# Criss-cross attention: late value projections, row exponentials loaded into the column weights' room, q read in place

## The chip, the core and the metric

The kernel runs on one core of one Trainium2 chip. The core has a matrix engine (TensorE, called PE in the profile; its weight loads are listed as PEld), three elementwise engines (VectorE or DVE, ScalarE or ACT, GpSimd or POOL), and queues through which SyncE (SP) and ScalarE issue DMA transfers. Each engine works through its own list of instructions in order; semaphores tie the lists together. The metric is the device time of one whole execution in microseconds, as the median over runs.

## The reference

The input `x` has 8 images of 512 channels by 96 by 96 pixels in fp32. For each image, 1x1 convolutions give `q` and `k` (64 channels each) and `v` (512 channels). Every pixel attends to the 96 pixels of its row and the 96 of its column, with one softmax over both:

```
e_row = einsum('ncyx,ncyi->niyx', q, k)
e_col = einsum('ncyx,ncix->niyx', q, k)     # diagonal set to -1e30
attn  = softmax(concat([e_row, e_col], axis=1), axis=1)
out   = einsum('niyx,ncyi->ncyx', a_row, v) + einsum('niyx,ncix->ncyx', a_col, v)
return gamma * out + x
```

## The kernel before

**Tiles.** An image is cut into `NB` = 24 blocks of 4 pixel rows (`BL` = 384 pixels), 512 channels into `CH` = 4 chunks of 128, and a block into `GR` = 3 groups of 128 pixels. Numbers that need more than 16 bits are split into a high and a low fp16 half, so a projection is three matmuls (high by high, high by low, low by high).

**Order.** Image 0 is projected first (`project(0, b, ...)` for 24 blocks). Then a hardware loop over `m` = 1 to 7 does `weights(m - 1)`, and after it the 24 blocks of image m with the output steps of image m - 1 spread among them. After the loop come `weights(7)` and the steps of image 7 by themselves. The order is written out by hand for each engine; each has its own `project`, `step` and `weights`.

**A block (`project`).** PE projects q and k (`project_qk`, L827, 12 matmuls of 384 columns), ScalarE keeps them in `qk_all` (q in partitions 0 to 63, k in 64 to 127, pixels in row order). Then come the values: `project_v` for the block's 3 groups, each 4 chunks of 3 matmuls of 512 columns (L836), so 36 matmuls a block. ScalarE takes the high half of each group (`value_hi`, L487), VectorE the low half (`value_lo`, L637), and SP stores both to DRAM (`store_v`, L275). PE makes the row energies (`row_energies`, L850: four fp32 matmuls, 64 partitions by 96 columns), VectorE their maxima, ScalarE their exponentials, and SP stores those to `row_exp_dram` (L280).

**A step.** For one chunk of channels (g) and 4 columns or 4 rows of pixels, SP loads values (`load_v`, L288), PE multiplies them by the weights (L873, 12 matmuls of 96 columns). A column step is kept in `kept`; a row step is added to it by VectorE (L654), GpSimd adds the residual x (L426), which SP has loaded into `res` (L297), and SP stores the output (L301). A chunk has 24 column steps and 24 row steps. They are dealt out to the blocks: two blocks of 12 column steps, then four blocks of 6 row steps, for each chunk. The last two blocks of an image, 22 and 23, hold the last 12 row steps of the last chunk of the image before.

**The weights.** `weights(k)` has four stages.

1. Column energies, 24 pieces i of 4 columns. GpSimd copies the columns of q and k out of `qk_all` with a stride of 96 elements into `qk_col` (L398; two buffers, which share their memory with the `v_slot` buffers). VectorE copies the k half from partitions 64 to 127 down to 0 to 63 into `k_col` (L691; two buffers). PE puts the diagonal into a PSUM bank (L899) and adds four fp32 matmuls of 64 partitions by 96 columns (L903), with q as the weights that are loaded. VectorE takes the maxima (L704), and the exponentials go to `col_exp`, which is the memory of `kept`: for even i by ScalarE alone (L529), for odd i by VectorE's subtraction (L710) and ScalarE (L536), with sums on VectorE (L695).
2. Statistics: the maxima and sums of rows and columns are joined in a chain of small instructions (L729 to L758).
3. Column weights, 24 pieces: GpSimd multiplies `col_exp` in place (L404), PE transposes the piece (L921), ScalarE and VectorE write the fp16 halves `colw_hi` (L543) and `colw_lo` (L766).
4. Row weights, 24 pieces: SP loads the row exponentials back from DRAM into `row_st`, which has two buffers (L341); piece i waits until GpSimd has used piece i - 2. GpSimd multiplies (L415) into `row_weight`, two buffers in `res`, PE transposes (L937), and ScalarE and VectorE write `roww_hi` (L549) and `roww_lo` (L778).

In the last two stages VectorE and ScalarE also prepare the first block of the next image (L612, L460, L630). After the row weights block 0 of the next image starts with `project_qk`.

Of the kernel before, what the change touches and what calls it, by code (L numbers as in the profile page):

```python
# [5 lines left out]
F32 = mybir.dt.float32  # L6
# [7 lines left out]
P = 128  # L14
# [19 lines left out]
COL_SLOTS = 2  # L34
ROW_SLOTS = 4
STEPS = 2 * NB
PER_IMAGE = CH * STEPS
# [13 lines left out]
def quarters(steps):  # L51

    n = len(steps)
    cuts = [(q * n + 3) // 4 for q in range(5)]
    if not steps[0][2]:
        cuts = [0, 0, n // 4, 5 * n // 8, n] if steps[0][3] == 0 else [0, n // 4, n // 2, 3 * n // 4, n]
    return [steps[cuts[q]:cuts[q + 1]] for q in range(4)]


# [6 lines left out]
def criss_cross(nc, x, wqkT, bqk, wvT, bv, gamma, out):  # L68
    ctx = ExitStack()
    with ctx:  # L70
# [3 lines left out]
        def sem(name):  # L74
            return ctx.enter_context(nc.semaphore(name))
# [57 lines left out]
                  for i in range(VR)]  # L133
        qk_col = [nc.alloc_sbuf_tensor_at(f"qk_col{i}", [P, BL], F32, offset=V_IN + i * BL * 4) for i in range(2)]
        k_col = [nc.alloc_sbuf_tensor_at(f"k_col{i}", [CQ, BL], F32, offset=V_IN + (2 + i) * BL * 4)
                 for i in range(2)]

        col_exp = kept[0:S, :]
        kept_by_col = kept[:, :].rearrange("p (y x) -> p x y", x=S)
        row_weight = [res[0:S, i, :] for i in range(2)]  # L140
        g_row = res[0:1, 2, 0:S].rearrange("p (b l) -> p b l", l=L)
# [56 lines left out]

        s_colqk = sem("qk_column_ready")
        s_kcol = sem("k_column_ready")  # L200
# [17 lines left out]
        s_cwlo = sem("colw_lo_ready")  # L218
        s_rin = [sem(f"row_exp_loaded{i}") for i in range(2)]
        s_rw = sem("row_weight_ready")  # L220
# [16 lines left out]
        def alone(eng):  # L237

            eng.sem_inc(s_passed, 1)
# [21 lines left out]
        def _(sp):  # L261
# [59 lines left out]
            def project(m, b, parts):  # L321

                if b > 0:
                    store_row_exp(m, b - 1)
                for q, part in enumerate(parts):
                    for s in part:
                        step(*s)
                    if q > 0:
                        store_v(m, b, q - 1)
                if b == NB - 1:  # L330
                    store_row_exp(m, b)

# [36 lines left out]
        def _(pool):  # L369
# [16 lines left out]

            qk_by_col = qk_all[:, :].rearrange("p (y x) -> p x y", x=S)

            def weights(k):
                pool.wait_ge(s_qkev, k * (2 * NB) + 2 * NB)  # L390
                alone(pool)
                pool.wait_ge(s_bmm, k * PER_IMAGE + SEED)
                alone(pool)
                for i in range(NB):
# [12 lines left out]
                for i in range(2):  # L407
                    pool.wait_ge(s_ost[i], k * (16 * CH * NB // RR) + 16 * SEED)
                    alone(pool)
                for i in range(NB):  # L410
                    pool.wait_ge(s_rin[i % 2], k * (8 * NB) + (i // 2 + 1) * 16)
                    alone(pool)
                    if i >= 2:
                        pool.wait_ge(s_rwT, k * NB + (i - 1))
                    pool.tensor_tensor(row_weight[i % 2].rearrange("p (l n) -> p l n", l=L),  # L415
                                       row_st[:, i % 2, :].rearrange("p (l n) -> p l n", l=L),
                                       row_factor[:, i * L:(i + 1) * L].unsqueeze(2).to_broadcast([S, L, S]),
                                       ALU.mult).then_inc(s_rw, 1)
# [21 lines left out]
        def _(act):  # L440
# [22 lines left out]
            def keep_qk(m, b):  # L463
                act.wait_ge(s_qk, m * NB + (b + 1))
                if b == 0:
                    ge(act, s_colqk, m * NB)
                act.activation(qk_all[:, b * BL:(b + 1) * BL], qk_ps, ACT.Identity, scale=sc_tab[:, b, 2:3],
# [5 lines left out]
            def row_exps(m, b):  # L473
                act.wait_ge(s_nmr, m * NB + (b + 1))
                ge(act, s_rst[b % 2], m * (8 * NB) + (b // 2) * 16)
                if b < 2:
                    ge(act, s_rw, m * NB)
                for r in range(L):
# [20 lines left out]
            def project(m, b, parts):  # L499
# [5 lines left out]
                for q, part in enumerate(parts):  # L505
                    within = [s for s in part if not s[2] and q > 0]
                    for s in within:
                        step(*s)
                    if q > 0:
                        value_hi(m, b, q - 1)  # L510
# [57 lines left out]
        def _(dve):  # L568
# [95 lines left out]
            def project(m, b, parts):  # L664
# [4 lines left out]
                for q, part in enumerate(parts):  # L669
# [3 lines left out]
                    if q == 3 and b + 2 < NB:  # L673
                        block_amax(m, b + 2)
                    if q > 0:
                        value_lo(m, b, q - 1)
# [9 lines left out]
            def weights(k, more):  # L686
                def column_k(i):
                    if i >= 2:
                        dve.wait_ge(s_ec, k * NB + (i - 1))
                    dve.wait_ge(s_colqk, k * NB + (i + 1))  # L690
                    dve.tensor_copy(k_col[i % 2][:, :], qk_col[i % 2][CQ:P, :]).then_inc(s_kcol, 1)  # L691

                def column_sum(i):
# [4 lines left out]

                column_k(0)
                for i in range(NB):  # L700
                    if i + 1 < NB:
                        column_k(i + 1)
                    dve.wait_ge(s_ec, k * NB + (i + 1))
# [98 lines left out]
        def _(pe):  # L802
# [19 lines left out]
            def project_qk(m, b):  # L822
# [6 lines left out]
                last.then_inc(s_qk, 1)  # L829

            def project_v(m, b, j, within):

                ge(pe, s_vlo, m * (NB * GR) + (b * GR + j - 1))
                for c in range(CH):
                    for i, (v, w) in enumerate(((xh, wv_hi), (xh, wv_lo), (xl, wv_hi))):
                        last = pe.matmul(v_ps[(b * GR + j) % 2], v[:, b % 2, c, j * P:(j + 1) * P], w[:, c, :],  # L836
                                         start=c == 0 and i == 0, stop=c == CH - 1 and i == 2)
                    if c == CH - 1:
                        last.then_inc(s_v, 1)
                    for s in within[c * len(within) // CH:(c + 1) * len(within) // CH]:  # L840
                        step(*s)
# [50 lines left out]
            def weights(k, more):  # L892
                pe.wait_ge(s_rexp, k * NB + NB)
                pe.wait_ge(s_out, k * (CH * NB) + SEED)
                for i in range(NB):
                    if i >= 4:
                        pe.wait_ge(s_cexp, k * NB + (i - 3))
# [31 lines left out]
                for i in range(NB):  # L929
# [5 lines left out]
                    for r in range(L):  # L935
                        line = slice(r * S, (r + 1) * S)
                        last = pe.transpose(e_ps[i % 4][:, line], row_weight[i % 2][:, line], ident[0:S, 0:S])  # L937
                    last.then_inc(s_rwT, 1)
# [40 lines left out]
```

## Time and profile before

| | |
|---|---|
| runs, us | 4442.51, 4449.99, 4461.28; median 4449.99 |
| the profiled execution, us | 4445.73, of which the span from first to last instruction is 4443.9 |
| mean granted TensorE clock | 0.848 of full speed |
| busy share of the span | PE 87%, PEld 56%, DVE 58%, ACT 42%, POOL 30% |
| DMA | 971.31 MB, mean 219 GB/s |

The busy share of PE is modelled from the pipelined matmuls and doesn't mean that PE works at its peak rate. A window row of the profile gives the length of a stretch, the busy time of each engine in it with the number of its instructions, the granted TensorE clock (1.00 is the level of 2.4 GHz, 0.50 that of 1.2 GHz), the busy share of the DMA engines and what they moved in GB/s.

### The profile page before, as it was taken

What the parts mean: (1) busy time and instruction counts of PE and PEld (TensorE: products, weight loads), DVE (VectorE), ACT (ScalarE), POOL (GpSimd) and SP (SyncE); (2) the same over time, 40 slices, a digit from 0 to 9 for tenths busy, and PEclk for the clock granted to TensorE, in tenths of its full rate; (3) what the DMA queues carried; (4) which work ended last, traced back from release to release, by engine and by line L of the source; (5) the groups of instructions that cost most, each with busy time, mean ns of one, the idle gap of its engine ahead of it and who ended that gap; (6) DMA issues with size and microseconds to landing.
All of it is one profiled execution on the core that took longest, in us unless ns stands there. A gap on an engine that the chain in (4) does not pass through costs nothing.

```text
span 4443.9 us, 101687 instructions
## 1 busy us (share of the span) xinstructions
PE 3845.2 (87%) x33072; PEld 2494.2 (56%) x33072; DVE 2583.5 (58%) x4191; ACT 1878.1 (42%) x4339; POOL 1337.3 (30%) x1359
## 2 busy tenths in 40 slices
PE   7997999979998799987999789987989979998666
PEld 3455555655555555565555555555555655556565
DVE  4555656655566566665566656555656656666433
ACT  3544444444444444444444444444444444444221
POOL 0004222432234322242222522224222332224424
PEclk9985999769996799968999599995999869997555
DMA  4542888638894499836899279981889638994589
GB/s 127 155 121 68 275 278 278 193 112 268 275 287 156 142 279 291 273 108 187 282 286 283 71 237 290 287 251 44 277 274 288 209 94 275 283 289 144 169 249 287
DMA packets 1064983, 971.31 MB, mean 219 GB/s; under 512 B 68048, under 2 KB 990160, under 8 KB 1064400
## 3 DMA queue, kind: packets, MB, share of 16 engines
q1 hardware_dynamic: 963024, 813.17, 59.4%
q10 hardware_dynamic: 101376, 151.01, 10.7%
q8 instruction: 288, 4.72, 0.4%
q14 instruction: 295, 2.42, 0.2%
HBM read 633.61 MB, written 330.30 MB: 217 GB/s over the span
## 4 chain that ended last, share of the span: by engine, by line
PE 29%; DMA 24%; DVE 12%; issue 11%; SPq 9%; POOL 8%; ACT 7%; POOLq 0%; ACTq 0%; DVEq 0%
DMA res<-in_x 11%; PE bank L836 10%; PE bank L873 8%; PE bank L903 7%; DMA v_slot<-v_dram 7%; DMA row_st<-row_exp_dram 4%; DVE xl L630 4%; POOL kept L404 3%; SPq L301 2%; POOL kept L426 2%; DVE v_st L637 2%; ACT row_st L480 2%; DMA out<-kept 2%; DVE x_amax L612 2%; PE bank L899 2%
## 5 line engine op out<-in xcount | busy, mean ns | idle before, releaser
L426 POOL TENSOR_TENSOR kept<-res,kept 128x384 f32<-128x384 f32 x768 | 860.7, 1125 | 2326.3 <-DMA res<-in_x 1668.7
L836 PE MATMUL bank<-wv_hi,xh 128*128 128x512 f16 x2304 | 890.4, 386 | 0.0
L836 PE MATMUL bank<-wv_lo,xh 128*128 128x512 f16 x2304 | 885.2, 384 | 0.0
L836 PE MATMUL bank<-wv_hi,xl 128*128 128x512 f16 x2304 | 884.4, 384 | 0.0
L637 DVE SCALAR_TENSOR_TENSOR v_st<-bank,v_st 128x512 f16<-128x512 f32 x576 | 395.2, 686 | 769.7 <-ACT v_st L487 768.7
L873 PE MATMUL bank<-colw_hi,v_slot 96*128 96x96 f16 x6144 | 550.9, 217 | 154.0 <-ACT kept L496 99.3
L873 PE MATMUL bank<-roww_hi,v_slot 96*128 96x96 f16 x6144 | 537.8, 215 | 136.1 <-DMA v_slot<-v_dram 112.8
L873 PEld LDWEIGHTS bank<-colw_hi,v_slot 96*128 96x128 f16 x6144 | 470.1, 104 | 277.1 <-ACT kept L496 140.3
L660 DVE TENSOR_SCALAR kept<-bank,u_col,gbv 128x384 f32<-128x384 f32 x384 | 348.8, 929 | 472.6 <-PE bank L873 343.7
L487 ACT ACTIVATE v_st<-bank 128x512 f16<-128x512 f32 x576 | 347.4, 603 | 643.8 <-PE bank L836 641.1
L496 ACT ACTIVATE kept<-bank,gbv,u_col 128x384 f32<-128x384 f32 x384 | 372.5, 999 | 498.7 <-PE bank L873 280.9
L873 PEld LDWEIGHTS bank<-roww_hi,v_slot 96*128 96x128 f16 x6144 | 450.8, 102 | 197.8 <-issue 74.7
L654 DVE SCALAR_TENSOR_TENSOR kept<-bank,u_row,kept 128x384 f32<-128x384 f32 x768 | 453.6, 609 | 153.8 <-PE bank L873 147.7
L480 ACT ACTIVATE row_st<-bank,stats 96x96 f32<-96x96 f32 x768 | 248.4, 330 | 594.3 <-DVE stats L644 594.3
L873 PE MATMUL bank<-colw_lo,v_slot 96*128 96x96 f16 x3072 | 489.8, 216 | 0.0
L873 PE MATMUL bank<-roww_lo,v_slot 96*128 96x96 f16 x3072 | 478.3, 215 | 0.0
L630 DVE SCALAR_TENSOR_TENSOR xl<-x_ring,sc_tab,xh 128x1536 f16<-128x1536 f32 x192 | 388.3, 2022 | 1.6 <-ACT xh L460 1.6
L836 PEld LDWEIGHTS bank<-wv_hi,xl 128*128 128x128 f16 x2304 | 226.8, 98 | 283.4 <-issue 16.5
L460 ACT ACTIVATE xh<-x_ring,sc_tab 128x1536 f16<-128x1536 f32 x192 | 302.4, 1575 | 179.2 <-DVE sc_tab L626 179.2
L873 PEld LDWEIGHTS bank<-colw_lo,v_slot 96*128 96x128 f16 x3072 | 319.7, 104 | 55.6 <-issue 6.3
L612 DVE TENSOR_REDUCE x_amax<-x_ring 128x1 f32<-128x1536 f32 x192 | 333.1, 1735 | 5.2 <-DMA x_ring<-in_x 5.2
L836 PEld LDWEIGHTS bank<-wv_hi,xh 128*128 128x128 f16 x2304 | 228.0, 99 | 170.9 <-issue 7.9
(115 smaller groups left out, 5477.9 us busy)
## 6 DMA issues: line engine op xcount, KB each, us to landing
v_slot<-v_dram SPq DMA_DIRECT2D x1536, 192.0 KB, 4.2
x_ring<-in_x ACTq DMA_DIRECT2D x192, 768.0 KB, 7.1
v_dram<-v_st SPq DMA_DIRECT2D x576, 256.0 KB, 4.6
res<-in_x SPq DMA_DIRECT2D x768, 192.0 KB, 5.0
out<-kept SPq DMA_DIRECT2D x768, 192.0 KB, 5.0
row_exp_dram<-row_st SPq DMA_DIRECT2D x192, 144.0 KB, 4.7
row_st<-row_exp_dram SPq DMA_DIRECT2D x192, 144.0 KB, 2.1
x_ring<-in_wvT SPq DMA_DIRECT2D x1, 1024.0 KB, 5.7
```

Of the source, the lines that this page charges most:

```text
L426: pool.tensor_tensor(kept[:, j * BL:(j + 1) * BL], res[:, j % RR, :], kept[:, j * BL:(j + 1) * BL], ALU.add).then_inc(s_out, 1)
L480: last = act.activation(row_st[:, b % 2, r * S:(r + 1) * S], er_ps[:, r * S:(r + 1) * S], ACT.Exp, bias=row_nmax[:, at:at + 1], accum_out= ...
L487: act.activation(v_st[:, j, :, 0, :], v_ps[(b * GR + j) % 2].rearrange("p (g c) -> p g c", g=CH), ACT.Copy, scale=1.0 / P_SCALE).then_inc( ...
L496: act.activation(kept_by_col[:, j * L:(j + 1) * L, :], b_ps[j % 3].rearrange("p (l n) -> p l n", l=L), ACT.Identity, scale=u_col[:, 0:1], ...
L612: dve.tensor_reduce(x_amax[:, b % 2:b % 2 + 1], x_ring[:, b % XR, :], AX.X, ALU.max, apply_absolute_value=True).then_inc(s_amax, 1)
L630: dve.scalar_tensor_tensor(out=xl[:, b % 2, :, :].rearrange("p c n -> p (c n)"), in0=x_ring[:, b % XR, :], scalar=sc_tab[:, b, 0:1], in1=x ...
L637: dve.scalar_tensor_tensor(out=v_st[:, j, :, 1, :], in0=v_ps[(b * GR + j) % 2].rearrange("p (g c) -> p g c", g=CH), scalar=1.0 / P_SCALE, ...
L654: dve.scalar_tensor_tensor(out=kept[:, at], in0=b_ps[j % 3], scalar=u_row[:, j:j + 1], in1=kept[:, at], op0=ALU.mult, op1=ALU.add).then_in ...
L660: dve.tensor_scalar(kept_by_col[:, j * L:(j + 1) * L, :], b_ps[j % 3].rearrange("p (l n) -> p l n", l=L), u_col[:, 0:1], gbv[:, g:g + 1], ...
L836: last = pe.matmul(v_ps[(b * GR + j) % 2], v[:, b % 2, c, j * P:(j + 1) * P], w[:, c, :], start=c == 0 and i == 0, stop=c == CH - 1 and i ...
L873: last = pe.matmul(b_ps[j % 3][:, r * S:(r + 1) * S], v[:, r, half, :], a[:, j * L + r, :], start=i == 0, stop=i == 2)
L903: last = pe.matmul(e_ps[i % 4][:, line], qk_col[i % 2][0:CQ, line], k_col[i % 2][:, line], start=False, stop=r == L - 1)
```

## The change

1. `LATE` = 2. The values of an image's blocks 22 and 23 (6 groups, 24 chunks, 72 matmuls) are no longer projected in those blocks. `late_values(i)` deals their chunks out to the pieces of the column energies in `weights`: four chunks (12 matmuls) ahead of piece 0, one chunk (3 matmuls) ahead of each of the pieces 1 to 20. `late_group(i)` says which group is then complete (at pieces 0, 4, 8, 12, 16, 20); ahead of that piece ScalarE and VectorE take its halves, and SP, at the head of its `weights`, stores it. PE's waits for the row exponentials and for the last output of the image before now stand behind the first 12 matmuls.
2. The row exponentials are loaded into `col_exp`, into the room of piece i of the column weights, as soon as PE has transposed that piece; 12 semaphores (`RX`) in place of 2. GpSimd multiplies them in place, PE transposes from there. `row_weight` goes, and with it GpSimd's wait for PE's transpose.
3. PE reads q for the column energies in place from `qk_all`, with a stride of 96 elements (384 bytes), as loaded weights. GpSimd copies only k, from partitions 64 to 127 straight to 0 to 63, into four `k_col` buffers (`KC`). VectorE's copy goes.

The core of the diff:

```diff
+def late_values(i):
+    for at in range(CH) if i == 0 else range(i + CH - 1, i + CH):
+        if at < LATE * GR * CH:
+            yield NB - LATE + at // CH // GR, at // CH % GR, at % CH
+def late_group(i):
+    return [(b, j) for b, j, c in late_values(i) if c == CH - 1]
...
 # sync, project(m, b, parts)
-                    if q > 0:
+                    if q > 0 and b < NB - LATE:
                         store_v(m, b, q - 1)
 # sync, weights(k)
                 def load_row_exp(i):
-                    if i >= 2:
-                        sp.wait_ge(s_rw, k * NB + (i - 1))
-                    sp.dma_start(row_st[:, i % 2, :], row_exp_dram[k, :, i, :]).then_inc(s_rin[i % 2], 16)
-                load_row_exp(0)
-                load_row_exp(1)
+                    if i >= RX:
+                        sp.wait_ge(s_rw, k * NB + (i - RX + 1))
+                        alone(sp)
+                    sp.wait_ge(s_cwT, k * NB + (i + 1))
+                    sp.dma_start(col_exp[:, i * BL:(i + 1) * BL], row_exp_dram[k, :, i, :])\
+                        .then_inc(s_rin[i % RX], 16)
+                for i in range(NB):
+                    for b, j in late_group(i):
+                        store_v(k, b, j)
...
                 for j in range(VR):
                     load_v(k, 0, False, j)
-                for i in range(2, NB):
+                for i in range(NB):
                     load_row_exp(i)
 # gpsimd, weights(k)
+                pool.wait_ge(s_out, k * (CH * NB) + SEED)
                 for i in range(NB):
-                    if i >= 2:
-                        pool.wait_ge(s_ec, k * NB + (i - 1))
+                    if i >= KC:
+                        pool.wait_ge(s_ec, k * NB + (i - KC + 1))
-                    pool.tensor_copy(qk_col[i % 2][:, :].rearrange("p (l y) -> p l y", l=L),
-                                     qk_by_col[:, i * L:(i + 1) * L, :]).then_inc(s_colqk, 1)
+                    pool.tensor_copy(k_col[i % KC][:, :].rearrange("p (l y) -> p l y", l=L),
+                                     k_by_col[:, i * L:(i + 1) * L, :]).then_inc(s_kcol, 1)
...
-                    if i >= 2:
-                        pool.wait_ge(s_rwT, k * NB + (i - 1))
-                    pool.tensor_tensor(row_weight[i % 2]..., row_st[:, i % 2, :]...,
+                    pool.wait_ge(s_rin[i % RX], k * (16 * NB // RX) + (i // RX + 1) * 16)
+                    pool.tensor_tensor(part, part,        # part = piece i of col_exp
 # scalar and vector, weights(k, ...), ahead of piece i
+                    for b, j in late_group(i):
+                        value_hi(k, b, j)                 # vector: value_lo(k, b, j)
 # tensor, weights(k, more)
-                pe.wait_ge(s_rexp, k * NB + NB)
-                pe.wait_ge(s_out, k * (CH * NB) + SEED)
                 for i in range(NB):
+                    for b, j, c in late_values(i):
+                        values(k, b, j, c)
+                    if i == 0:
+                        pe.wait_ge(s_rexp, k * NB + NB)
+                        pe.wait_ge(s_out, k * (CH * NB) + SEED)
...
-                        last = pe.matmul(e_ps[i % 4][:, line], qk_col[i % 2][0:CQ, line], k_col[i % 2][:, line],
+                        last = pe.matmul(e_ps[i % 4][:, line], q_by_col[:, i * L + r, :], k_col[i % KC][:, line],
                                          start=False, stop=r == L - 1)
```

## Rows read from the trace of the kernel before

**Rows 1.** Windows: stages between image 1's last block and image 2's first.
```profile
core 0: us, PE busy (x) PEld busy (x) DVE busy (x) ACT busy (x) POOL busy (x), PEclk, DMA share, GB/s
834.60:841.10 6.50, 0.02 (x2) 0.01 (x1) 2.08 (x4) 1.38 (x8) 2.57 (x3) 0.61 0.78 220
841.10:890.80 49.70, 48.23 (x216) 36.13 (x216) 34.00 (x70) 22.66 (x108) 18.18 (x22) 0.50 0.12 39
916.40:956.30 39.90, 20.93 (x102) 13.96 (x101) 15.77 (x27) 13.65 (x27) 20.89 (x25) 0.50 0.28 82
```
**Rows 2.** Lines of GpSimd, whole span: busy, mean ns of one, idle before and its releaser.
```profile
L415 POOL TENSOR_TENSOR res<-row_st,res 96x384 f32<-96x384 f32 x192 | 165.6, 867 | 150.3 <-DMA row_st<-row_exp_dram 147.6
L398 POOL COPY qk_col<-qk_all 128x384 f32<-128x384 f32 x192 | 158.0, 825 | 536.9 <-ACT k_low L470 297.4 <-PE bank L903 225.6 <-issue 13.9
```
**Rows 3.** Timeline of the column weights on POOL, then the chain within the row weights.
```profile
897.57 18.86 POOL L404 TENSOR_TENSOR kept<-kept,res 96x384 f32<-96x384 f32 x24 [11.27 <-DVE res L758]
...
917.38 2.09 DMA row_st<-row_exp_dram
```
**Rows 4.** Timeline of PE (start us, us, what): values, row energies, image 1's first column energies.
```profile
832.55 0.38 PE L836 MATMUL bank<-wv_lo,xh 128*128 128x512 f16 x1
832.77 0.38 PE L836 MATMUL bank<-wv_hi,xl 128*128 128x512 f16 x1
833.08 0.92 PE L850 MATMUL bank<-k_low,qk_all 64*96 64x96 f32 x8
...
841.10 0.55 PE L899 MATMUL bank<-neg_diag,ident_bf 96*96 96x384 bf16 x1 [6.48 <-DVE k_col L691]
841.58 1.59 PE L903 MATMUL bank<-k_col,qk_col 64*96 64x96 f32 x8
843.10 0.55 PE L899 MATMUL bank<-neg_diag,ident_bf 96*96 96x384 bf16 x1
```
**Rows 5.** Windows of L426 alone (us, POOL busy, clock, DMA, GB/s): blocks 22 and 23; tail.
```profile
806.40:834.60 28.20, 14.10 (x13) 1.00 1.02 316
4400.60:4440.60 40.00, 22.83 (x24) 0.50 1.06 316
```
**Rows 6.** Timeline of PE at the start of image 1's block 0, after row weights.
```profile
424.60 0.53 PE L827 MATMUL bank<-xh,wqk_hi 128*128 128x384 f16 x1
...
426.79 0.33 PE L827 MATMUL bank<-xl,wqk_hi 128*128 128x384 f16 x1
```
**Rows 7.** Windows, all engines: a stretch among the blocks of image 1.
```profile
743.70:757.40 13.70, 10.57 (x138) 7.48 (x139) 8.36 (x11) 8.29 (x10) 0.00 (x0) 1.00 0.70 213
```
**Rows 8.** Timeline of POOL where image 1's column energies begin.
```profile
839.24 1.58 POOL L398 COPY qk_col<-qk_all 128x384 f32<-128x384 f32 x2 [2.17 <-issue]
```
**Rows 9.** Lines of DVE and ACT within the column energies of image 1.
```profile
L704 DVE TENSOR_REDUCE stats<-bank 96x4 f32<-96x384 f32 x24 | 13.3, 554 | 13.6 <-PE bank L903 13.6
L695 DVE TENSOR_REDUCE stats<-kept 96x4 f32<-96x384 f32 x11 | 6.0, 549 | 0.3
L710 DVE TENSOR_TENSOR kept<-bank,stats 96x384 f32<-96x384 f32 x12 | 6.6, 554 | 0.4
L536 ACT ACTIVATE kept<-kept 96x384 f32<-96x384 f32 x12 | 6.3, 523 | 14.5 <-DVE kept L710 14.5
```
**Rows 10.** Lines, whole span: halves of a value; contiguous (L654) and strided (L660) writes.
```profile
L637 DVE SCALAR_TENSOR_TENSOR v_st<-bank,v_st 128x512 f16<-128x512 f32 x576 | 395.2, 686 | 769.7 <-ACT v_st L487 768.7
L487 ACT ACTIVATE v_st<-bank 128x512 f16<-128x512 f32 x576 | 347.4, 603 | 643.8 <-PE bank L836 641.1
L654 DVE SCALAR_TENSOR_TENSOR kept<-bank,u_row,kept 128x384 f32<-128x384 f32 x768 | 453.6, 609 | 153.8 <-PE bank L873 147.7
L660 DVE TENSOR_SCALAR kept<-bank,u_col,gbv 128x384 f32<-128x384 f32 x384 | 348.8, 929 | 472.6 <-PE bank L873 343.7
```
**Rows 11.** Windows: block 22 of image 0, and its block 23 to the first column energy.
```profile
285.00:296.40 11.40, 11.29 (x60) 5.70 (x61) 6.35 (x11) 5.86 (x14) 0.00 (x0) 1.00 0.29 85
296.40:309.70 13.30, 10.71 (x56) 5.34 (x56) 4.14 (x8) 5.79 (x21) 1.61 (x2) 1.00 0.31 91
```

More of the change, by code:

```diff
@@ L35 @@
 ROW_SLOTS = 4
+LATE = 2
+RX = 12
+KC = 4
 STEPS = 2 * NB
@@ L133, in criss_cross @@
                   for i in range(VR)]
-        qk_col = [nc.alloc_sbuf_tensor_at(f"qk_col{i}", [P, BL], F32, offset=V_IN + i * BL * 4) for i in range(2)]
-        k_col = [nc.alloc_sbuf_tensor_at(f"k_col{i}", [CQ, BL], F32, offset=V_IN + (2 + i) * BL * 4)
-                 for i in range(2)]
+        k_col = [nc.alloc_sbuf_tensor_at(f"k_col{i}", [CQ, BL], F32, offset=V_IN + i * BL * 4) for i in range(KC)]
+        q_by_col = qk_all[0:CQ, :].rearrange("p (y x) -> p x y", x=S)
+        k_by_col = qk_all[CQ:P, :].rearrange("p (y x) -> p x y", x=S)
         col_exp = kept[0:S, :]
         kept_by_col = kept[:, :].rearrange("p (y x) -> p x y", x=S)
-        row_weight = [res[0:S, i, :] for i in range(2)]
         g_row = res[0:1, 2, 0:S].rearrange("p (b l) -> p b l", l=L)
@@ L197, in criss_cross @@
         s_rst = [sem(f"row_exp_stored{i}") for i in range(2)]
-        s_colqk = sem("qk_column_ready")
         s_kcol = sem("k_column_ready")
@@ L218, in criss_cross @@
         s_cwlo = sem("colw_lo_ready")
-        s_rin = [sem(f"row_exp_loaded{i}") for i in range(2)]
+        s_rin = [sem(f"row_exp_loaded{i}") for i in range(RX)]
         s_rw = sem("row_weight_ready")
@@ L385, in _ @@
             pool.sem_inc(s_out, SEED)
-            qk_by_col = qk_all[:, :].rearrange("p (y x) -> p x y", x=S)
             def weights(k):
@@ L393, in weights @@
                 alone(pool)
+                pool.wait_ge(s_out, k * (CH * NB) + SEED)
+                alone(pool)
                 for i in range(NB):
-                    if i >= 2:
-                        pool.wait_ge(s_ec, k * NB + (i - 1))
+                    if i >= KC:
+                        pool.wait_ge(s_ec, k * NB + (i - KC + 1))
                         alone(pool)
-                    pool.tensor_copy(qk_col[i % 2][:, :].rearrange("p (l y) -> p l y", l=L),
-                                     qk_by_col[:, i * L:(i + 1) * L, :]).then_inc(s_colqk, 1)
+                    pool.tensor_copy(k_col[i % KC][:, :].rearrange("p (l y) -> p l y", l=L),
+                                     k_by_col[:, i * L:(i + 1) * L, :]).then_inc(s_kcol, 1)
+                pool.wait_ge(s_kcol, k * NB + NB)
+                alone(pool)
                 pool.wait_ge(s_colf, k + 1)
@@ L406, in weights @@
                                        ALU.mult).then_inc(s_cw, 1)
-                for i in range(2):
-                    pool.wait_ge(s_ost[i], k * (16 * CH * NB // RR) + 16 * SEED)
-                    alone(pool)
                 for i in range(NB):
-                    pool.wait_ge(s_rin[i % 2], k * (8 * NB) + (i // 2 + 1) * 16)
-                    alone(pool)
-                    if i >= 2:
-                        pool.wait_ge(s_rwT, k * NB + (i - 1))
-                    pool.tensor_tensor(row_weight[i % 2].rearrange("p (l n) -> p l n", l=L),
-                                       row_st[:, i % 2, :].rearrange("p (l n) -> p l n", l=L),
+                    part = col_exp[:, i * BL:(i + 1) * BL].rearrange("p (l n) -> p l n", l=L)
+                    pool.wait_ge(s_rin[i % RX], k * (16 * NB // RX) + (i // RX + 1) * 16)
+                    pool.tensor_tensor(part, part,
                                        row_factor[:, i * L:(i + 1) * L].unsqueeze(2).to_broadcast([S, L, S]),
@@ L465, in keep_qk @@
                 if b == 0:
-                    ge(act, s_colqk, m * NB)
+                    ge(act, s_ec, m * NB)
                 act.activation(qk_all[:, b * BL:(b + 1) * BL], qk_ps, ACT.Identity, scale=sc_tab[:, b, 2:3],
@@ L475, in row_exps @@
                 ge(act, s_rst[b % 2], m * (8 * NB) + (b // 2) * 16)
-                if b < 2:
-                    ge(act, s_rw, m * NB)
                 for r in range(L):
@@ L508, in project @@
                         step(*s)
-                    if q > 0:
+                    if q > 0 and b < NB - LATE:
                         value_hi(m, b, q - 1)
@@ L674, in project @@
                         block_amax(m, b + 2)
-                    if q > 0:
+                    if q > 0 and b < NB - LATE:
                         value_lo(m, b, q - 1)
@@ L686, in weights @@
             def weights(k, more):
[L687 to L691, printed above, removed]
                 def column_sum(i):
@@ L697, in column_sum @@
                                       ALU.add).then_inc(s_csum, 1)
-                column_k(0)
                 for i in range(NB):
-                    if i + 1 < NB:
-                        column_k(i + 1)
+                    for b, j in late_group(i):
+                        value_lo(k, b, j)
                     dve.wait_ge(s_ec, k * NB + (i + 1))
@@ L829, in project_qk, with values @@
                 last.then_inc(s_qk, 1)
+            def values(m, b, j, c):
+                if c == 0:
+                    ge(pe, s_vlo, m * (NB * GR) + (b * GR + j - 1))
+                for i, (v, w) in enumerate(((xh, wv_hi), (xh, wv_lo), (xl, wv_hi))):
+                    last = pe.matmul(v_ps[(b * GR + j) % 2], v[:, b % 2, c, j * P:(j + 1) * P], w[:, c, :],
+                                     start=c == 0 and i == 0, stop=c == CH - 1 and i == 2)
+                if c == CH - 1:
+                    last.then_inc(s_v, 1)
             def project_v(m, b, j, within):
-                ge(pe, s_vlo, m * (NB * GR) + (b * GR + j - 1))
                 for c in range(CH):
[L835 to L839, printed above, removed]
+                    if b < NB - LATE:
+                        values(m, b, j, c)
                     for s in within[c * len(within) // CH:(c + 1) * len(within) // CH]:
@@ L935, in weights @@
                     for r in range(L):
-                        line = slice(r * S, (r + 1) * S)
-                        last = pe.transpose(e_ps[i % 4][:, line], row_weight[i % 2][:, line], ident[0:S, 0:S])
+                        at = i * L + r
+                        last = pe.transpose(e_ps[i % 4][:, r * S:(r + 1) * S], col_exp[:, at * S:(at + 1) * S],
+                                            ident[0:S, 0:S])
                     last.then_inc(s_rwT, 1)
```

## The prediction

> **What bounds the kernel now.** PE is the engine with the most busy time, but the change touches stretches with other limits, so I read it stage by stage: the windows first, then the lines, the chain of waits and the timeline within a stage. There are eight turns of `weights`, one an image, much alike; I work one out (image 1's) and multiply.
>
> The windows [rows 1] show a turn. The column energies take 49.7 us with PE busy for 48.2 of them and the granted clock at 0.50, so at 1.2 GHz: PE is the limit. The row weights take 39.9 us in which no engine is busy for more than 20.9: a stage of waiting. The lines say for what [rows 2]: over the span GpSimd's row products (L415) stood idle for 150.3 us, 147.6 of it for the load of the row exponentials. The chain shows the pattern [rows 3]: a load of 2.09 us, then the two products that its two buffers allow, then again a load. The last two blocks of an image run with the DMA engines full (share 1.02) at 316 GB/s, the same rate as in the tail, where steps run alone [rows 5].
>
> **A. Row weights.** The loads go into rooms that come free one by one while the column weights run, 12 deep, so by the time GpSimd has done its last column product at least 12 pieces have landed; piece 12 is issued after row product 0, about 9 us ahead of its use, against a landing time of 2.1 us [rows 3]. What is left is GpSimd's own pace. The same in-place product runs 24 times in 18.86 us in the column weights [rows 3]; about 1.3 us pass from the last product to the next image's block 0. 20.2 in place of 39.9 us [rows 1]: -19.7 us a turn, -158 in eight. Next in line is the chain PE, ScalarE, VectorE behind GpSimd: VectorE has 15.8 us of work in this stage, PE 20.9 with block 0's beginning and at 1.2 GHz [rows 1], so they keep up, though barely. If their pace set the stage at 26 us, A were -110; at best it is -162. On SP the loads stand behind the six late value stores and four value loads; SP has nothing else to issue until block 0, and in the energies, where the stores fall, the DMA engines were 12% busy [rows 1].
>
> **B. Column energies.** Added: 72 value matmuls, 6 high and 6 low halves, 6 stores of 256 KB. Removed: 24 VectorE copies and one hop in front of each piece. PE is the limit, so its clock decides. At 1.2 GHz a piece takes 2.00 us from one L899 to the next [rows 4]. At 2.4 GHz a value matmul takes 0.22 and four fp32 energies with their eight records 0.9 [rows 4]; with the diagonal's 0.2 I take 1.13 for a piece and 1.78 with its three value matmuls. Pieces 1 to 20 and four pieces without values then take 35.6 + 4.5 = 40.1 us, where 24 x 2.0 = 48.2 went before: -8.1. At 1.2 GHz the three matmuls (512 columns each) add 1.28 us to each of 20 pieces: +25.6.
>
> Which level? Before, PE stood still for 6.5 us ahead of the stage [rows 1], and from then on its matmuls ran at the low level. Now 12 dense value matmuls fill that gap. They are of the kind that block 0 starts with, and there the clock came back within the first 12: the first is 0.53 us long, the ninth 0.33 [rows 6]. Among the blocks the clock stays at 1.00 in stretches where PE is busy for 77% only [rows 7]; PE would be busier than that here, with a third of its time in dense fp16 work. So I take 2.4 GHz from piece 1 or 2 on. The 12 start after the turn of the loop (GpSimd's cost 2.17 us of issue [rows 8]; I give PE as much), at about 837, and take 2.6 us at the high, 5.1 at the low level. GpSimd's first column was ready 0.8 us after 839.24 [rows 8], and the hop over VectorE goes, so the energies begin between 840.2 and 842.1 where they began at 841.1: I charge +1.3, and +1.3 for a low first stretch and for VectorE's pause. B is -5.5 a turn, -44 in all; from -8.1 x 8 = -65 to +27 x 8 = +216.
>
> VectorE is next: four pieces cost it 4 x 0.554 + 2 x 0.554 + 2 x 0.549 [rows 9] and one low half of 0.686 [rows 10], 5.1 us, plus a wait for ScalarE's 0.523 [rows 9] and 0.603 [rows 10]: 6.2 against PE's 7.1. GpSimd's copy (0.825 [rows 2]) fits in 1.78.
>
> **q in place.** The trace has no weight load with a stride of 384 bytes. At the high level eight records in 0.92 us make 0.085 a load and matmul, (0.92 - 0.32) / 7 [rows 4]. Nearest strided rows: GpSimd's copy reads with this stride at 0.825 for 384 elements [rows 2], as fast as its contiguous product (18.86 / 24 [rows 3]); VectorE's strided write takes 929 ns where a contiguous one takes 609 [rows 10], 1.53 times. So a load costs nothing more, or 0.045 us (x 192 x 8: +69 us), at worst GpSimd's 2.15 ns an element, 0.206 us (+186). I take nothing: the one strided read here showed no loss. The Trainium skill speaks against it (SBUF — State Buffer, section Door 1: The DMA port swizzle): an access that crosses into a new 16-byte line pays a penalty, and here each element does. By it the +69 would be due and the forecast 4268; GpSimd's read in this trace does not bear it out, VectorE's write does.
>
> **C. Blocks 22 and 23.** They lose 2 x 36 value matmuls (15.6 us of PE) and six stores (1.57 MB). They stay full of DMA: 12 row steps and two stores of exponentials. The tail makes 24 adds in 40 us, 1.74 us a step over the 23 gaps [rows 5]: 20.9, plus 0.9 for the exponentials and 0.8 for the pauses of `project_qk`, 22.6 in place of 28.2 [rows 5]: -5.6, in seven turns -39. Ends: 0 (DMA as slow as now) and -8 a turn.
>
> **D. Image 0** has no steps in its last blocks. Block 22 falls from 11.4 us [rows 11] to the chain q/k, its two evictions, the split of block 23: about 7.4. Block 23 to the first column energy falls from 13.3 to about 7, since GpSimd waits only for the evictions of q and k. -10, once (-4 to -13).
>
> **Sum.** -158 - 44 - 39 - 10 = -251 us on the profiled execution's 4445.7 (span 4443.9 and 1.8 around it): 4195. The median of the runs lies 4 us above that execution, so I forecast 4199 us.
>
> **Rivals.**
>
> R1, the clock stays low in the column energies. For it: it was at 0.50 there in every turn, and the energies are thin matmuls (64 partitions by 96 columns). Against it: rows 6 and 7. In all turns: B = +27 x 8 = +216, sum +9, 4459 us, no change; chance 0.08. In two to four of the eight turns, 32 us each: 4265 to 4330; chance 0.14.
>
> R2, q's strided loads set the pace (the other side). At GpSimd's 0.206 us a load, eight loads a piece take 1.65 us, PE's matmuls get thin, and the clock stays at 1.2 GHz: a piece takes 1.65 + 0.48 + 1.28 = 3.4 us in place of 2.0. Over 24 pieces, with the entry: +30 x 8 = +240; with A, C and D +33: 4483 us, slower. At the low clock it decides from any load above the 0.16 us that a matmul hides; at the high clock only from 0.085 + 251 / 1536 = 0.25 us. For it: L660 [rows 10]. Against: GpSimd's read. Chance 0.05. The page's rule named above speaks for it as well.
>
> R3, the row weights don't shrink to GpSimd's pace, because the transposes at 1.2 GHz behind ScalarE's and VectorE's work for the next image hold them at about 30 us: A = -79, 4278 us. For it: PE's 20.9 us of work at the low clock [rows 1]. Against: GpSimd no longer waits for PE there. Chance 0.10.
>
> **How the numbers follow.** Forecast 0.60, R1 0.22, R2 0.05, R3 0.10, something else 0.03. The likeliest case's own range, from the ends of A to D and half of the +69, is 4150 to 4260; with R3 and the lesser part of R1 4150 to 4330 holds about 8 in 10. A measurement of this kernel can tell about 0.5%, 22 us, from no change. Faster: 0.60 + 0.14 + 0.10 and most of the rest, 0.86; same 0.07; slower 0.07.
>
> **What would show it.** A: GpSimd's row products back to back, some 19 us for 24, no idle time for the row load. B: the stage near 42 us with the granted clock at 1.00, a piece every 1.8 us; a piece every 3.3 at 0.50 is R1, records of L903 wider than 0.085 at the high clock are R2. C: blocks 22 and 23 in 22 to 23 us at a DMA share of 1. GpSimd idle for PE's chain in the row weights, or block 0 long after GpSimd's last product, is R3. The forecast is wrong if the turn of weights (841 to 956 before) does not fall from 115 to about 90 us.

## The result, and the profile after

The changed kernel takes 4382.3 us (median of 4 runs, 4378.1 to 4404.9), the kernel before 4451.6 beside it (4 runs, 4442.5 to 4461.3): a ratio of 0.986, 95% interval 0.983 to 0.989. The interval lies below 1, so the changed kernel is faster, but by less than 2%: by 69 us where 251 were forecast, and outside the range. Of the executions reported below one, of the kernel with q copied again (4330.7 us), fell into a slower state of the chip and is left out of that kernel's median and ratio. The profiled execution took 4386.2 us (span 4384.4), 59.5 us less in span than that of before.

The stages, from start to start of their first and last instructions on the engine named (on PE where none is) in the two traces (mean of turns 1 to 6, us; the last column is the sum over all turns of the span; block 23 ends with PE's last matmul of a step):

| stage | before | after | over the span |
|---|---|---|---|
| block 22 | 14.3 | 12.0 | |
| block 23 | 13.8 | 12.1 | -27 with block 22 |
| from there to the first energy | 7.0 | 8.2 | +6 |
| energies, first to last diagonal | 46.2 | 53.5 | +59 |
| column weights | 18.8 | 18.8 | 0 |
| GpSimd's row products, first to last | 38.9 | 18.0 | -165 |
| last row product to last transpose | 1.5 | 11.2 | +68 |
| image 0's blocks 22 and 23 | | | -7 |
| all other blocks; tail | | | +12; -6 |

These make -60. Two lines have the wrong sign: the energies grew, and behind the last row product something new takes 11 us. The windows of the changed kernel show the same stages around image 1's weights (blocks 22 and 23, gap, energies, column weights, row weights):

```profile
core 0: us, PE busy (x) PEld busy (x) DVE busy (x) ACT busy (x) POOL busy (x), PEclk, DMA share, GB/s
804.00:828.10 24.10, 17.53 (x192) 13.76 (x188) 11.92 (x21) 6.92 (x21) 12.23 (x13) 0.79 1.00 307
828.10:835.80 7.70, 5.04 (x15) 1.62 (x13) 1.08 (x2) 1.57 (x9) 3.65 (x5) 0.56 0.67 199
835.80:891.60 55.80, 55.30 (x276) 40.54 (x276) 27.98 (x52) 25.22 (x113) 18.80 (x23) 0.98 0.16 52
...
899.40:918.20 18.80, 17.61 (x95) 13.94 (x95) 16.35 (x27) 12.58 (x22) 18.80 (x24) 0.50 0.33 95
918.20:947.30 29.10, 16.17 (x102) 12.89 (x101) 26.70 (x26) 12.98 (x27) 18.87 (x25) 0.55 0.21 62
```

Read against [rows 1]: in the energies the granted clock is 0.98 where it was 0.50, and still the stage is longer, with PE busy for 55.3 of 55.8 us. In the row weights VectorE is busy for 26.7 us, 10.9 more than before, with one instruction fewer. A busy time that grows while the work doesn't is the thing to follow: some records have become longer.

The lines over the whole span say which:

```profile
L919 PE MATMUL bank<-k_col,qk_all 64*96 64x96 f32 x1536 | 299.5, 337 | 0.0
...
L430 POOL TENSOR_TENSOR kept<-kept,res 96x384 f32<-96x384 f32 x192 | 150.9, 827 | 0.0
L953 PE MATMUL bank<-ident,kept 96*96 96x96 f32 x768 | 127.3, 340 | 90.8 <-DVE roww_lo L785 90.3
L644 DVE SCALAR_TENSOR_TENSOR xl<-x_ring,sc_tab,xh 128x1536 f16<-128x1536 f32 x192 | 475.8, 2478 | 4.9 <-ACT xh L474 4.9
```

GpSimd's row products (L430, in [rows 2] L415) have lost their 150 us of waiting, and PE's row transposes (L953) wait 90.3 us for VectorE's `roww_lo` (L785), where it was 3.7 before. VectorE's split of the next image's input (L644, the low half of x) has a mean of 2478 ns. By its own durations (minimum, median, maximum) nearly all are as ever and a few are eight times as long:

```profile
L644 DVE SCALAR_TENSOR_TENSOR xl<-x_ring,sc_tab,xh x192: 1806/1810/14443, 32.4 to 3985.5; 128x1536 f16<-128x1536 f32 x192
```

Before, the same line's maximum was 2.63 us and its total 388.3: the 87.5 us that it grew are seven splits, one ahead of each next image, of 12.5 us more. The timelines of the row weights of image 1, first VectorE's, then GpSimd's, then PE's, show where a long one lies:

```profile
921.73 2.59 DVE L785 TENSOR_TENSOR roww_lo<-bank,roww_hi 96x384 f16<-96x384 f32 x5 [1.23 <-ACT roww_hi L563]
924.25 14.44 DVE L644 SCALAR_TENSOR_TENSOR xl<-x_ring,sc_tab,xh 128x1536 f16<-128x1536 f32 x1
938.61 10.15 DVE L785 TENSOR_TENSOR roww_lo<-bank,roww_hi 96x384 f16<-96x384 f32 x19
```

```profile
918.20 18.87 POOL L430 TENSOR_TENSOR kept<-kept,res 96x384 f32<-96x384 f32 x24
```

```profile
919.18 7.12 PE L953 MATMUL bank<-ident,kept 96*96 96x96 f32 x36
...
939.21 8.29 PE L953 MATMUL bank<-ident,kept 96*96 96x96 f32 x60 [12.90 <-DVE roww_lo L785]
```

The split starts at 924.25, in the middle of GpSimd's 24 products, and ends 1.6 us after the last of them (918.20 + 18.87 = 937.07). A free split takes 1.81. VectorE's 19 other low halves stand behind it in VectorE's list, PE's transposes behind those, and block 0 of the next image behind the transposes. Before, GpSimd paused between products for its loads, and the split found a gap. Image 1's turn in the trace of before, first VectorE, then GpSimd:

```profile
925.75 1.80 DVE L630 SCALAR_TENSOR_TENSOR xl<-x_ring,sc_tab,xh 128x1536 f16<-128x1536 f32 x1
```

```profile
923.97 0.82 POOL L415 TENSOR_TENSOR res<-row_st,res 96x384 f32<-96x384 f32 x1 [0.25 <-DMA row_st<-row_exp_dram]
926.17 2.85 POOL L415 TENSOR_TENSOR res<-row_st,res 96x384 f32<-96x384 f32 x2 [1.38 <-DMA row_st<-row_exp_dram]
```

There the split came first and was 1.80 us long, and the product that started behind it was the one held up: the first of the two at 926.17 took 2.06 us, where one takes 0.82. The same product stands out in each of the seven turns (1.99 to 2.10 us).

The energies have the other long record. A piece of the changed kernel on PE:

```profile
852.68 0.33 PE L915 MATMUL bank<-neg_diag,ident_bf 96*96 96x384 bf16 x1
852.94 1.55 PE L919 MATMUL bank<-k_col,qk_all 64*96 64x96 f32 x8
854.43 0.39 PE L843 MATMUL bank<-wv_hi,xh 128*128 128x512 f16 x1
854.65 0.38 PE L843 MATMUL bank<-wv_lo,xh 128*128 128x512 f16 x1
854.87 0.38 PE L843 MATMUL bank<-wv_hi,xl 128*128 128x512 f16 x1
855.09 0.33 PE L915 MATMUL bank<-neg_diag,ident_bf 96*96 96x384 bf16 x1
```

The value matmuls follow each other at 0.22 us, the high level of [rows 4]. The eight fp32 records with q read in place take 1.55 us, where L850 of [rows 4] needed 0.92 at that level: 0.165 from the start of one record to the next in place of 0.085. A piece takes 2.41 us and was to take 1.78.

### The profile page after: what moved, and what is told of

It reads as the page before. It is cut to its first block, busy times and chain, and to the rows that moved or that the text cites. A ratio compares the mean times of both kernels' runs of the same rounds, so it can differ in the third digit from the quotient of the medians.

```text
span 4384.4 us, 101277 instructions
## 1 busy us (share of the span) xinstructions
PE 3818.4 (87%) x33072; PEld 2508.7 (57%) x33072; DVE 2588.8 (59%) x3999; ACT 1872.1 (43%) x4339; POOL 1323.5 (30%) x1359
## 4 chain that ended last, share of the span: by engine, by line
PE 37%; DMA 21%; DVE 16%; issue 10%; SPq 7%; ACT 7%; POOL 3%; ACTq 0%; DVEq 0%; POOLq 0%
PE bank L843 13%; DMA res<-in_x 10%; PE bank L886 8%; DMA v_slot<-v_dram 8%; PE bank L919 7%; DVE xl L644 6%; DMA out<-kept 3%; DVE v_st L651 3%; DVE x_amax L626 2%; ACT row_st L492 2%; POOL kept L440 2%; PE bank L937 2%; PE bank L953 2%; SPq L314 2%; ACT v_st L499 2%
## 5 line engine op out<-in xcount | busy, mean ns | idle before, releaser
L843 PE MATMUL bank<-wv_hi,xh 128*128 128x512 f16 x2304 | 899.5, 390 | 18.1 <-issue 18.1
L886 PE MATMUL bank<-roww_hi,v_slot 96*128 96x96 f16 x6144 | 554.2, 218 | 175.8 <-DMA v_slot<-v_dram 152.1
L886 PEld LDWEIGHTS bank<-roww_hi,v_slot 96*128 96x128 f16 x6144 | 461.8, 104 | 240.3 <-issue 91.3
L886 PE MATMUL bank<-roww_lo,v_slot 96*128 96x96 f16 x3072 | 492.4, 218 | 0.0
L644 DVE SCALAR_TENSOR_TENSOR xl<-x_ring,sc_tab,xh 128x1536 f16<-128x1536 f32 x192 | 475.8, 2478 | 4.9 <-ACT xh L474 4.9
L886 PEld LDWEIGHTS bank<-colw_lo,v_slot 96*128 96x128 f16 x3072 | 320.5, 104 | 59.1 <-issue 10.9
L626 DVE TENSOR_REDUCE x_amax<-x_ring 128x1 f32<-128x1536 f32 x192 | 333.0, 1734 | 5.2 <-DMA x_ring<-in_x 5.2
```

The source lines that it names most:

```text
L626: dve.tensor_reduce(x_amax[:, b % 2:b % 2 + 1], x_ring[:, b % XR, :], AX.X, ALU.max, apply_absolute_value=True).then_inc(s_amax, 1)
L644: dve.scalar_tensor_tensor(out=xl[:, b % 2, :, :].rearrange("p c n -> p (c n)"), in0=x_ring[:, b % XR, :], scalar=sc_tab[:, b, 0:1], in1=x ...
L886: last = pe.matmul(b_ps[j % 3][:, r * S:(r + 1) * S], v[:, r, half, :], a[:, j * L + r, :], start=i == 0, stop=i == 2)
```

## The experiments

Two suspects, each with its own experiments: the split that GpSimd shuts out (first two runs), and q's strided loads (the third and the fifth). The fourth and the last three price the parts against each other.

**The split behind the row products.** VectorE takes the split after its last low half, so GpSimd's products are over.

```diff
 # vector, weights(k, more), row loop
                     dve.tensor_tensor(roww_lo ...)
-                    if more and i == 4:
-                        split_lo(k + 1, 0)
+                if more:
+                    split_lo(k + 1, 0)
```

> VectorE's low split of the next image's first block (two operands in SBUF) is moved from row piece 4 to behind the 24 row pieces. In the changed kernel it took 14.4 us in each of seven turns, until GpSimd's products ended, and the first block began 11.2 us after GpSimd's last product. Theory L (a two-operand SBUF read of VectorE is shut out while GpSimd works back to back): the split takes 1.8 us here, the first block begins about 3.3 us after the last product, -7.9 us in seven turns, about 4327 us. Rival M (the split is slowed by the row loads that DMA writes into SBUF meanwhile): the loads are over by then, so the same here. Rival O (the time is PE's chain at 1.2 GHz, the split only fills it): the first block still begins about 10 us after the last product, no change, about 4382 us.

Measured: 4360.3 us, ratio 0.980 (0.975 to 0.986) to the kernel before. All splits are back to their old length:

```profile
L644 DVE SCALAR_TENSOR_TENSOR xl<-x_ring,sc_tab,xh x192: 1804/1810/2630, 32.1 to 3947.6; 128x1536 f16<-128x1536 f32 x192
```

The last transpose comes 1.4 us behind the last product instead of 11.2. But the next image's block 0 now waits for the split, 3.3 us more in place of 0.1, so a turn gains 6.6, 46 us in seven. In the profiled executions the gain is 35.7 us, in medians 22, with intervals that overlap those of the change. That the split's place cost the time is shown; what kept it, not yet.

**GpSimd pauses once.** The split stays where it was, and GpSimd waits ahead of its ninth row product until the split is done.

```diff
 # gpsimd, weights(k, more), row loop
+                    if more and i == 8:
+                        pool.wait_ge(s_xl, k * NB + (NB + 1))
+                        alone(pool)
                     pool.tensor_tensor(part, part, ...)
```

> The split stays at row piece 4, but GpSimd waits for it ahead of its row product 8. Theory L: the split ends about 1.9 us after GpSimd stops, so it takes some 2 to 3 us, GpSimd loses 2 us, the first block begins some 1.5 to 2.5 us after the last product, about 4330 us. Rival M: the row loads go on while GpSimd stands (pieces 12 to 19 are issued by products 0 to 7), the split keeps most of its 14 us, GpSimd stands for all of it, and the stage grows to about 31 us, 4390 us or more.

Measured: 4356.4 us, in a single execution. GpSimd's timeline, and the split on VectorE's:

```profile
903.73 6.33 POOL L433 TENSOR_TENSOR kept<-kept,res 96x384 f32<-96x384 f32 x8
911.85 12.62 POOL L433 TENSOR_TENSOR kept<-kept,res 96x384 f32<-96x384 f32 x16 [1.79 <-DVE xl L647]
```

```profile
909.76 1.91 DVE L647 SCALAR_TENSOR_TENSOR xl<-x_ring,sc_tab,xh 128x1536 f16<-128x1536 f32 x1
```

Nothing else in the stage was changed, loads and stores included, and with GpSimd still for 1.79 us the split takes 1.91 us. The row loads went on in that pause: this kernel's window has a DMA share of 0.68.

```profile
909.70:911.90 2.20, 1.35 (x8) 0.80 (x6) 2.20 (x3) 1.27 (x3) 0.41 (x2) 0.50 0.68 192
```

In the latter part of the change's long split, on the other hand, the DMA engines stood still (share 0.00), and the split was held all the same:

```profile
930.00:938.70 8.70, 0.00 (x0) 0.00 (x0) 8.70 (x2) 0.00 (x0) 7.07 (x10) 0.50 0.00 0
```

So GpSimd's products held it, not the DMA traffic beside it. The last transpose follows 1.5 us behind the last product. The Trainium skill states the lock (SBUF — State Buffer, section Who interferes with whom): a VectorE instruction with two inputs from SBUF contends with a GpSimd instruction that reads SBUF, and the one that comes second blocks. The traces agree (the split 14.44 us beside 1.81 when it comes second, a product 2.06 beside 0.82 when that does), and the changed kernel's shows that the block lasts over a whole row of back-to-back GpSimd instructions, some 16 here.

**q by steps.** The pieces of the energies read q with six different patterns in turn, by piece number modulo 6: the change's own (step 96), steps of 1, 2, 4 and 8 elements, and, as the sixth, step 96 for the matrix that streams through, with the weights contiguous. This kernel's energies are made from other numbers than the reference's.

```diff
+                    kind = i % 6       # steps(n): every n-th element of qk_all
-                        pe.matmul(e_ps, q_by_col[...], k_col[...])
+                        pe.matmul(e_ps, *operands(kind))
```

> The column energies read other numbers than the reference's: by piece modulo 6, q as loaded weights with a step of 96 elements (as in the change), 1, 2, 4 and 8 elements, and (piece 5) q weights with step 1 and a moving operand with step 96. Theory S (a load whose elements each lie in a 16-byte line of their own goes at half rate): steps 1 and 2 give 0.085 us a load and matmul at 2.4 GHz, steps 4, 8 and 96 give 0.165. Rival S2 (any step other than 1 is slow): 2 as slow as 96. Rival S3 (the slowness is not the step but qk_all itself, or GpSimd reading it at the same time): step 1 gives 0.165 too. The moving operand with step 96: 0.165 if its reads obey the same rule, 0.085 if not.

Measured, in PE's timeline of six pieces that follow each other (steps 96, 1, 2, 4, 8, then 96 in the streaming matrix):

```profile
846.05 1.55 PE L936 MATMUL bank<-k_col,qk_all 64*96 64x96 f32 x8
...
848.46 0.92 PE L936 MATMUL bank<-k_col,qk_all 64*96 64x96 f32 x8
...
850.22 0.95 PE L936 MATMUL bank<-k_col,qk_all 64*96 64x96 f32 x8
...
852.01 1.65 PE L936 MATMUL bank<-k_col,qk_all 64*96 64x96 f32 x8
...
854.51 1.67 PE L936 MATMUL bank<-k_col,qk_all 64*96 64x96 f32 x8
...
857.03 1.53 PE L936 MATMUL bank<-qk_all 64*96 64x96 f32 x8
```

From one record to the next these are 85 ns at step 1, 88 to 90 at step 2, 176 to 178 at step 4, 180 at step 8, 165 at step 96. The price jumps between steps of 8 and of 16 bytes and does not grow beyond. At step 1 it is 85 ns although the weights still come out of `qk_all`, so the step is what costs, not the tensor. That is the form of the rule that the prediction named and set aside (the Trainium skill, SBUF — State Buffer, section Door 1: The DMA port swizzle): what counts is whether a 16-byte line serves more than one element. This run agrees for PE's weights, and for its streaming matrix in the one strided case tried, step 96. At the low level a matmul of this kind takes 0.16 us by itself (eight in 1.59 us in [rows 4]), so most of the price should be hidden there; the next run shows it.

**Part 1 undone.** All values back in their blocks, q in place and the row loads as changed.

```diff
-LATE = 2
+LATE = 0
```

> The changed kernel without part 1: the values of blocks 22 and 23 are projected in those blocks again. Theory (strided loads of 0.165 us are nearly hidden at 1.2 GHz, where a record takes 0.160 anyway): the column energies go back to 0.50 of the clock and about 46.5 us a turn in place of 53.5 (-7 x 8), blocks 22 and 23 back to 28 us (+3.8 x 7, and some +6 in image 0): about 4360 us, a little faster than the change. Rival (late values bring time as well as the clock): about 4410 us, slower than the change.

Measured: 4344.0 us, ratio 0.975 (0.970 to 0.981). Without its first part the change is faster, with intervals apart. The energies of a turn:

```profile
838.20:887.40 49.20, 48.97 (x216) 36.87 (x216) 24.08 (x46) 22.39 (x107) 18.53 (x23) 0.50 0.10 34
```

At 0.50 they take 46.9 us from first to last diagonal, 0.7 more than before: at the low level q in place is nearly free, and VectorE, with its copies gone, is busy for 24.1 us where [rows 1] has 34.0. Blocks 22 and 23 are back at 28.1. The split is still shut out (14.4 us at most), so that loss does not hang on part 1.

**q copied again.** GpSimd copies q's piece into one of two small buffers ahead of k's, so that PE loads it contiguously.

```diff
-KC = 4
+KC = 3
+QC = 2
 # gpsimd, weights(k)
+                    pool.tensor_copy(q_col[i % QC] ..., q_by_col[:, i * L:(i + 1) * L, :]).then_inc(s_qcol, 1)
                     pool.tensor_copy(k_col[i % KC] ..., k_by_col[:, i * L:(i + 1) * L, :]).then_inc(s_kcol, 1)
 # tensor, weights(k)
-                        ... q_by_col[:, i * L + r, :], k_col[i % KC][:, line]
+                        ... q_col[i % QC][:, line], k_col[i % KC][:, line]
```

> The changed kernel with q copied again: GpSimd copies q's columns as well as k's (two copies of 0.83 us a piece, two q buffers, three k buffers), PE loads q with step 1. Everything else as in the change, the blocked split too. Theory S (elements in lines of their own halve the rate of PE's loads): a piece with values falls from 2.40 to 1.78 us, one without from 1.78 to 1.13, the column energies from 53.5 to 40 to 43 us a turn, about -90 us in eight turns, 4290 us. Rival G (two copies of 0.83 and the wait for two buffers make GpSimd the limit): about 2.0 us a piece, 48 us a turn, -44 us, 4340 us.

Measured: 4267.9 us (median of three), ratio 0.959 (0.955 to 0.963). The energies take 41.1 us first to last diagonal (53.5 in the change). Their window, and that of the row weights, where the split is still shut out:

```profile
816.00:857.30 41.30, 40.08 (x268) 24.84 (x268) 26.02 (x49) 23.43 (x104) 38.51 (x46) 0.98 0.18 58
886.50:916.00 29.50, 16.59 (x102) 13.58 (x101) 27.00 (x26) 12.97 (x27) 18.84 (x24) 0.54 0.20 61
```

The clock stays at 0.98 with the loads contiguous. GpSimd's two copies (0.84 and 0.83 us) now fill 38.5 of 41.3 us: it is nearly the bound, as a piece with values takes 1.80 on PE.

**Both mended: q copied and the split behind.** The edits of the first and the fifth experiment together.

> Both repairs: q copied by GpSimd, and VectorE's low split of the next image's first block behind the 24 row pieces. If the two causes are separate their gains add: what e5 gains and the 46 us by which the e1 stages fell, about 4250 us. If they are not (the DMA-bound blocks take back what the weights give), about 4290 us.

Measured: 4244.6 us, ratio 0.955 (0.951 to 0.959), the fastest median of the study. Energies and row weights, the latter up to block 0's start:

```profile
812.10:855.40 43.30, 41.25 (x277) 25.69 (x276) 27.24 (x52) 25.40 (x113) 38.26 (x46) 0.97 0.19 63
882.20:905.00 22.80, 19.91 (x103) 13.86 (x102) 16.59 (x28) 14.03 (x28) 18.90 (x25) 0.50 0.27 79
```

VectorE's busy time in the row weights is back at 16.6, and the stage at 22.8 us. The two gains add up: 4382.3 less the medians' differences (22 and 114) is 4246.

**Part 1 undone, split behind.** The edits of the fourth and the first together.

> The change without part 1 (values stay in blocks 22 and 23) and with the split behind the row pieces; q still in place. The column energies at 1.2 GHz as without part 1 (46.9 us), blocks 22 and 23 at 28 us, the row weights with 1.4 us to the last transpose and 3.3 to the next block: 4344 - 46 = about 4298 us. Against e6 it tells what part 1 is worth once q's loads are not slow: theory: e6 is some 45 us faster (6 us in the energies, 4 in the last blocks a turn); rival (part 1 brings nothing even then): the same within 15 us.

Measured: 4307.8 us, ratio 0.968 (0.966 to 0.970). Against the kernel with both mended this is 63 us slower, with intervals apart. The two differ in part 1 and in q's copy, and q in place costs 0.7 us a turn at the low level: so I estimate part 1 at some 57 us once q's loads are contiguous (the kernel with q copied and without part 1 was not run), where in the change as made it lost 38 (4382.3 beside 4344.0).

**q copied and GpSimd's pause.** The fifth and the second together: the split is taken early but alone.

> q copied by GpSimd, and in place of moving the split GpSimd waits for it ahead of row product 8. From the stages: 19.9 + 1.5 + 0.2 us from the first row product to the next block (pause) against 18.0 + 1.4 + 3.3 (split behind), so 1.1 us a turn less than e6, 8 us in all: about 4237 us, which three rounds can hardly tell from e6. If the pause also delays PE's chain, about 4255 us.

Measured: 4256.6 us, ratio 0.960 (0.956 to 0.963). Its row weights take 21.5 us a turn, about 1 less than with the split behind, and the last transpose follows the last product by 1.4 us in both, so the pause delays nothing on PE; but in time the two can't be told apart.

## Why the prediction was wrong

**B is the step that failed most: -44 forecast, +65 measured** (energies +59, the gap ahead of them +6). Its clock part came in: 0.98 over the stage, and 0.96 to 0.99 in the other turns, so R1 is refuted. What failed is "I take nothing: the one strided read here showed no loss". A record takes 0.165 us where 0.085 was assumed, and 0.080 x 192 x 8 = 123 us, about the 109 that the step missed; the loads were contiguous again in the fifth experiment, and the stage fell from 53.5 to 41.1 us. GpSimd's copy was the wrong row: 2.15 ns an element is so slow a reader that a doubled read time need not show (an argument; no run tested it). My alternative of 0.130 a load, +69 us, had the right cause at about half the price. The rule of the Trainium skill that I set aside with it (SBUF — State Buffer, section Door 1: The DMA port swizzle) names that cause, as the third experiment showed. R2 asked for loads slow enough to hold the clock down, which did not come, but its place, q's loads setting the piece's pace, is what the trace shows. The gap grew by 1.1 us a turn, about the 1.3 charged for the entry: in image 1's turn the 12 values began 2.4 us behind the last step and took 4.8, most of them at the low level.

**A: -158 forecast, -97 measured.** The loads and GpSimd's pace came as worked out (products 18.9 us for 24, no wait; -165). What failed is "they keep up, though barely". I summed VectorE's busy time, 15.8 us, and did not ask what each instruction reads beside GpSimd's now unbroken products. The split, by the trace of before 1.80 us long, took 14.44. The sign stood in that trace: the row product that met the split there took 2.06 us instead of 0.82. R3 had the place (work for the next image in the row weights) and the size (about 30 us; measured 29.1) at a chance of 0.10, but not the cause: not PE's slow clock or the pace of three engines, but one shut-out instruction.

**C: -39 forecast, -27 measured.** 24.2 us in place of 22.6, at a full DMA share as assumed. Which term of the 22.6 fell short was not tried. The rate was 307 GB/s (316 in [rows 5]); at 316 the same bytes would take 23.4 us, an estimate from the two rows, so the rate makes some 0.7 of the 1.6 us. The clock was 0.79 (1.00 before), but the tail of [rows 5] kept 316 GB/s at 0.50, so the lower clock need not be the reason.

**D: -10 forecast, -7 measured**, within its ends.

**The sum.** A's 61 and B's 109 us make 170 of the 191 us between the 4195 forecast for the profiled execution and its 4386.2; C's 12, D's 3 and 6 in the other blocks and the tail are the rest. With both mended, the kernel takes 4244.6 us, 46 above the forecast of 4199 and inside its range: most of what was worked out was there to be had, and two ways of reading operands, q's with a stride and the split's two from SBUF, took it back.

## What to carry to other kernels

A copy that seems to waste an engine's time may be what gives a faster engine contiguous operands; before it is dropped, price the strided read on the engine that takes it over, at the clock at which it will run, as a loss that is hidden at half the clock comes out at full speed. When a wait is taken out of one engine, ask which instructions of the others lived in its pauses. An instruction whose record grows without more work is the place to look, and its minimum, median and maximum find it faster than any sum of busy times.

## What the runs showed of the hardware that was not expected

- A VectorE instruction with two operands in SBUF (L644) does not share with GpSimd's back-to-back products; it ended only when they had, after eight times its length, while the products kept their pace (827 ns, beside 823 with the split behind). Where the split came first, in the kernel before, the product waited (2.06 us instead of 0.82). VectorE's instructions with one operand in SBUF ran at full speed beside GpSimd's products: the maximum over x (L626) took 1.74 us in the column weights, its median over the span, and the five low halves (L785) ahead of the split 0.54 to 0.55 each in the row weights.

```profile
908.73 1.74 DVE L626 TENSOR_REDUCE x_amax<-x_ring 128x1 f32<-128x1536 f32 x1
```

- PE's fp32 records of 96 columns cost 85 ns at steps of 1 element, 88 to 90 at 2, 176 to 180 at 4 and 8, 165 at 96, all as loaded weights; with step 96 in the streaming operand instead it was 165 too.
- With 12 value matmuls ahead of the energies and 3 between pieces the clock was 0.96 to 0.99 over a whole stage that runs at 0.50 without them, before and in the fourth experiment; that held with strided and with contiguous loads.
